# Feed-forward stage: scaling of h, the sum with the residual rows and the layer-norm shift moved to GpSimd, h and its scales in two buffers

**Trace summary.** The page is one execution under the profiler, slowest core; times in us unless marked ns, Lnnn a source line. Parts: engine busy times, 40 slices in busy tenths (PEclk is TensorE's granted clock), DMA queues, the critical chain, the costliest instruction groups (busy, mean ns, idle before and its releaser), DMA issues.

```text
span 1858.1 us, 31698 instructions
## 1 busy us (share of the span) xinstructions
PE 1740.7 (94%) x11050; PEld 1476.5 (79%) x11050; DVE 1327.3 (71%) x2976; ACT 835.9 (45%) x1457; POOL 1091.6 (59%) x877
## 2 busy tenths in 40 slices
PE   4999999999979999999999999697899999999985
PEld 3888888888879999999999998584566666666663
DVE  4566666667536666666666632758899999999973
ACT  5332333432146666666666511453444444444442
POOL 2344444554478989898898711101466666666674
PEclk9999999999979999999999999798999999999997
DMA  3001111113366565665656593410000000000000
GB/s 125 12 24 47 35 35 35 35 35 112 120 215 214 198 215 189 207 206 192 212 201 217 202 360 141 156 46 1 1 1 12 1 12 13 1 12 12 12 1 23
DMA packets 53569, 180.67 MB, mean 97 GB/s; under 512 B 7414, under 2 KB 27510, under 8 KB 38358
## 3 DMA queue, kind: packets, MB, share of 16 engines
q1 hardware_dynamic: 46982, 161.49, 25.6%
q0 software_dynamic: 6480, 17.83, 2.6%
HBM read 155.96 MB, written 24.42 MB: 97 GB/s over the span
## 4 chain that ended last, share of the span: by engine, by line
PE 36%; DVE 23%; issue 9%; POOL 2%; DMA 1%; ACT 0%; DVEq 0%; POOLq 0%; SPq 0%; ACTq 0%
DVE scores_left L2198 6%; PE up_ps L1490 4%; DVE best L2192 3%; PE y_ps L1512 3%; PE y_ps L1508 3%; PE y_ps L1510 3%; PE up_ps L1493 3%; PE up_ps L1492 3%; PE gate_ps L1490 2%; PE gate_ps L1493 2%; PE gate_ps L1492 2%; DVE own_ps L2230 2%; DVE up_ps L1717 2%; PE up_ps L1544 2%; PE gate_ps L1544 2%
## 5 line engine op out<-in xcount | busy, mean ns | idle before, releaser
L1773 POOL TENSOR_TENSOR up_lo<-up_raw,up_hi 128x1024 fp32r<-128x1024 f32 x120 | 284.0, 2395 | 3.2 <-ACT up_hi L1580 3.1
L1712 DVE SCALAR_TENSOR_TENSOR silu<-tanh,gate_ps 128x512 f32<-128x512 f32 x120 | 82.5, 688 | 129.5 <-ACT tanh L1626 129.5
L2421 POOL TENSOR_SCALAR hm<-hm 128x704 f32<-128x704 f32 x32 | 63.2, 1975 | 156.0 <-ACT hm L2686 156.0
L1490 PE MATMUL up_ps<-x_hi,up_hi 128*128 128x256 f32 x480 | 142.3, 297 | 6.2 <-DVE h_lo L1665 3.8
L1780 POOL TENSOR_TENSOR down_lo<-down_raw,down_hi 128x2048 fp32r<-128x2048 f32 x30 | 138.5, 4616 | 0.7
L1508 PE MATMUL y_ps<-down_hi,h_hi 128*128 128x256 f32 x480 | 138.5, 289 | 0.0
L1490 PE MATMUL gate_ps<-x_hi,up_hi 128*128 128x256 f32 x480 | 135.7, 283 | 1.5 <-DVE x_lo L1659 1.5
L1493 PE MATMUL up_ps<-x_hi,up_lo 128*128 128x256 f32 x480 | 135.8, 283 | 0.0
L1512 PE MATMUL y_ps<-down_hi,h_lo 128*128 128x256 f32 x480 | 135.7, 283 | 0.0
L1510 PE MATMUL y_ps<-down_lo,h_hi 128*128 128x256 f32 x480 | 135.5, 282 | 0.0
L1492 PE MATMUL up_ps<-x_lo,up_hi 128*128 128x256 f32 x480 | 135.4, 282 | 0.0
(11 more groups left out here) (424 smaller groups left out, 5290.0 us busy)
## 6 DMA issues: line engine op xcount, KB each, us to landing
up_raw<-in_gupT SPq DMA_DIRECT2D x66, 1024.0 KB, 5.2
down_raw<-in_downT SPq DMA_DIRECT2D x33, 1024.0 KB, 4.9
y_back<-by_token SPq DMA_DIRECT2D x8, 1024.0 KB, 5.3
xs<-dispatch SPq DMA_DIRECT2D x30, 260.0 KB, 2.7
up_one<-in_gupT SPq DMA_DIRECT2D x6, 1024.0 KB, 7.3
xT<-in_xT SPq DMA_DIRECT2D x8, 512.0 KB, 3.7
xin<-in_x SPq DMA_DIRECT2D x8, 512.0 KB, 3.4
up_two<-in_gupT SPq DMA_DIRECT2D x4, 1024.0 KB, 7.2
```

The source lines that it names most:

```text
L1490: nc.tensor.matmul(out, up_hi[:, m, cols], x_hi[:, d, :], start=(d == 0), stop=False)
L1773: nc.gpsimd.tensor_tensor(up_lo[:, tiles, :], up_raw[:, n * G * PIECE:(n + 1) * G * PIECE].rearrange("p (m n) -> p m n", m=G), up_hi[:, ti ...
```

**Starting point.**

| What | us |
|---|---|
| median of three runs | 1860.08 |
| profiled execution, its own time | 1859.84 |
| its span on the chip | 1858.1 |
| one slot of the full pipeline (VectorE's first instructions at 1583.05 and 1599.95) | 16.9 |
| busy in 1580 to 1660: VectorE / TensorE / GpSimd / ScalarE | 80.00 / 79.59 / 55.39 / 38.05 |
| busy in 1800 to 1820: VectorE / TensorE / GpSimd / ScalarE | 12.69 / 15.62 / 12.86 / 6.82 |
| time from the end of the attention's last masking (1786.97) to the end | about 71 |

**Task.**

```python
def fp4_quant_dequant(x):                  # blocks of 16 along the last dim
    scale = jnp.max(jnp.abs(xb), axis=-1, keepdims=True) / 6.0
    scale = jnp.maximum(scale, 1e-12)
    q = _GRID[searchsorted(_MID, jnp.abs(xb / scale))] * jnp.sign(xb / scale) * scale

def _L1_ffn_ref(x, w_gate, w_up, w_down):  # x 4x1024x256, inner width 704
    gate, y = fp4_linear(x, w_gate), fp4_linear(x, w_up)
    return fp4_linear(jax.nn.silu(gate) * y, w_down)

x = _layernorm(x + _L1_attn_ref(x, ...))   # scores 1024x1024, top 32 of each row kept
x = _layernorm(x + _L1_ffn_ref(x, ...))
```

**Modification.** Part 3 of `scale_h` (the product of h with its inverse scales), the sum of y with the residual rows, the variance's epsilon and the shift leave VectorE. GpSimd does the product, the sum and the layer-norm scalars; ScalarE first copies y from PSUM to SBUF (`take_y`). The scaled h (`ha`) and `hscale` have two buffers. In slots in which tile t-1 has no attention left, GpSimd issues `scale_h(e)` ahead of the last rounding step of tile e-1, otherwise at the end of the slot. ScalarE's `keep_hx` waits for all transposes of the slot before its first copy.

```diff
             def scale_h(t, part):                            # VectorE
                 if part == 0:
                     dve.wait_ge(h_done, t * 2 + 2)
-                    if t:
-                        dve.wait_ge(hq_done, t)
+                    if t >= 2:
+                        dve.wait_ge(hq_done, t - 1)
...
-                op = scaled(part, h[:, :], ha[:, :], hscale[:, :], hover, FF)
-                op.then_inc(h_scaled if part == 3 else h_step, 1)
+                op = scaled(part, h[:, :], None, hscale[:, t % 2, :], hover, FF)
+                op.then_inc(h_step, 1)
...
-                if feeds(0):
-                    scale_h(e, 3)
...
-                if feeds(2):
-                    centre(y, s)
...
+            def add_y(t):                                    # GpSimd
+                pool.wait_ge(y_taken, t + 1)
+                if t >= 2:
+                    pool.wait_ge(finished, t - 1)
+                nc.gpsimd.tensor_tensor(pre[:, t % 2, :], y_kept[:, :], g.rows[:, t, :],
+                                        ALU.add).then_inc(y_added, 1)
+            def spread(t):
+                ...
+                nc.gpsimd.tensor_tensor(vare[:, :], mv[:, 1:2], eps[:, :], ALU.add).then_inc(spread_step, 1)
+                nc.gpsimd.tensor_tensor(shift[:, s:s + 1], mv[:, 0:1], minus_one[:, :], ALU.mult)...
+                nc.gpsimd.tensor_tensor(rstd[:, s:s + 1], vare[:, :], g.neg_half[:, 0:1], ALU.pow)...
+                nc.gpsimd.tensor_tensor(shift[:, s:s + 1], shift[:, s:s + 1], rstd[:, s:s + 1], ALU.mult)...
+            def scale_h(t):
+                pool.wait_ge(h_step, t * 3 + 3)
+                nc.gpsimd.tensor_tensor(by_block(ha[:, t % 2, :]), by_block(h[:, :]), spread_out(hover, P, FF // QB),
+                                        ALU.mult).then_inc(h_scaled, 1)
...
             def one(t, e, attends, feeds):                   # GpSimd
...
+                if feeds(2):
+                    add_y(e - 2)
                 if feeds(1):
                     round_h(e - 1, 1)
                     round_h(e - 1, 2)
+                ahead = feeds(0) and not attends(1)
+                if ahead:
+                    scale_h(e)
                 if attends(3):
                     spread_attended(t - 3)
                 if feeds(1):
                     round_h(e - 1, 3)
                 if feeds(2):
                     spread(e - 2)
+                if feeds(0) and not ahead:
+                    scale_h(e)
...
             def keep_hx(slot):                               # ScalarE
+                act.wait_ge(x_turned, x_sets(slot) + 1)
                 if has_h:
-                    act.wait_ge(h_turned, h_no + 1)
...
-                act.wait_ge(x_turned, x_sets(slot) + 1)
...
+            def take_y(t):
+                act.wait_ge(y_full, t + 1)
+                if t:
+                    act.wait_ge(y_added, t)
+                nc.scalar.copy(y_kept[:, :], y_ps).then_inc(y_taken, 1)
```

More of the change, by code:

```diff
@@ L2086, in stage_attention_and_ffn @@
         xs, xm, xq, xscale, xqT = g.ffn["xs4"], g.ffn["xm"], g.ffn["xq"], g.ffn["xscale"], g.ffn["xqT"]
[L2087 to L2090, removed]
+        hm, hq, hscale = g.ffn["hm"], g.ffn["hq"], g.ffn["hscale"]
+        tanh, h, pre = g.ffn["tanh4"], sb("h4", [P, FF]), g.ffn["pre4"]
+        ha, hqT = g.ffn["ha"], sb("hqT", [P, NKF, P])
+        stats, mv = sb("stats4", [P, 6]), sb("mv4", [P, 2])
+        y_kept, hover = sb("y_kept", [P, DM]), sb("hover", [P, FF // QB])
         vare, rstd, pause = sb("vare4", [P, 1]), sb("rstd4", [P, 2]), sb("pause4", [P, 1])
@@ L2122, in stage_attention_and_ffn @@
         xa = own_ps[:, 0:DM]
-        xover, hover = own_ps[:, DM:DM + DM // QB], own_ps[:, DM + DM // QB:cut]
+        xover = own_ps[:, DM:DM + DM // QB]
         largest = own_ps[:, cut:cut + FF // QB]
-        mv = own_ps[:, cut + FF // QB:cut + FF // QB + 2]
         scored, scores_in = sem("scored"), sem("scores_in")
@@ L2134, in stage_attention_and_ffn @@
         w_turned, w_kept = sem("w_turned"), sem("w_kept")
-        x_step, h_step, pool_step, ln_step = sem("x_step"), sem("h_step"), sem("pool_step4"), sem("ln_step4")
+        x_step, h_step, pool_step, stats4_done = sem("x_step"), sem("h_step"), sem("pool_step4"), sem("stats_done4")
         x_scaled, xq_done, x_turned, xT_done = sem("x_scaled"), sem("xq_done"), sem("x_turned"), sem("xT_done")
@@ L2139, in stage_attention_and_ffn @@
         x_size, h_size = sem("x_size"), sem("h_size")
-        h_scaled, hq_done, h_turned, hT_done = sem("h_scaled"), sem("hq_done"), sem("h_turned"), sem("hT_done")
-        y_full, y_added, var_ready, rstd_done = sem("y4_full"), sem("y_added"), sem("var_ready4"), sem("rstd_done4")
+        h_scaled, hq_done, hT_done = sem("h_scaled"), sem("hq_done"), sem("hT_done")
+        y_full, y_added, y_taken = sem("y4_full"), sem("y_added"), sem("y_taken")
+        mv4_done, spread_step = sem("mv_done4"), sem("spread_step4")
         shift_done, finished, stored = sem("shift_done4"), sem("finished4"), sem("stored4")
@@ L2285, in times_up @@
                 dve.wait_ge(silu_done, t * 2 + a + 1)
+                if t:
+                    dve.wait_ge(h_scaled, t)
                 nc.vector.scalar_tensor_tensor(out=h[:, a * HALF:(a + 1) * HALF], in0=tanh[:, a, :], scalar=0.5,
@@ L2292, in finish @@
                 if part == 0:
[L2293 to L2297, removed]
-                elif part == 1:
[L2299 to L2314, removed]
+                    dve.wait_ge(y_added, t + 1)
+                    nc.vector.bn_stats(stats[:, :], pre[:, s, :]).then_inc(stats4_done, 1)
+                elif part == 1:
+                    dve.wait_ge(stats4_done, t + 1)
+                    if t:
+                        dve.wait_ge(shift_done, t)
+                    nc.vector.bn_aggr(mv[:, :], stats[:, :]).then_inc(mv4_done, 1)
             def one(t, e, attends, feeds):
@@ L2323, in one @@
                     search(t, 0)
-                if feeds(2):
-                    finish(y, s, 0)
                 if attends(1):
@@ L2338, in one @@
                 if feeds(2):
-                    finish(y, s, 1)
+                    finish(y, s, 0)
                 if feeds(-1):
@@ L2346, in one @@
                 if feeds(2):
-                    finish(y, s, 2)
+                    finish(y, s, 1)
                 if feeds(-1):
                     round_x(x, 3)
-                if feeds(2):
-                    finish(y, s, 3)
                 if attends(1):
@@ L2409, in select @@
                                         ALU.mult).then_inc(selected, 1)
-            def spread(t):
-                pool.wait_ge(var_ready, t + 1)
+            def add_y(t):
+                pool.wait_ge(y_taken, t + 1)
                 if t >= 2:
                     pool.wait_ge(finished, t - 1)
-                nc.gpsimd.tensor_tensor(rstd[:, t % 2:t % 2 + 1], vare[:, :], g.neg_half[:, 0:1],
-                                        ALU.pow).then_inc(rstd_done, 1)
+                nc.gpsimd.tensor_tensor(pre[:, t % 2, :], y_kept[:, :], g.rows[:, t, :],
+                                        ALU.add).then_inc(y_added, 1)
+            def spread(t):
+                s = t % 2
+                pool.wait_ge(mv4_done, t + 1)
+                if t >= 2:
+                    pool.wait_ge(finished, t - 1)
+                nc.gpsimd.tensor_tensor(vare[:, :], mv[:, 1:2], eps[:, :], ALU.add).then_inc(spread_step, 1)
+                nc.gpsimd.tensor_tensor(shift[:, s:s + 1], mv[:, 0:1], minus_one[:, :],
+                                        ALU.mult).then_inc(spread_step, 1)
+                pool.wait_ge(spread_step, t * 3 + 2)
+                nc.gpsimd.tensor_tensor(rstd[:, s:s + 1], vare[:, :], g.neg_half[:, 0:1],
+                                        ALU.pow).then_inc(spread_step, 1)
+                pool.wait_ge(spread_step, t * 3 + 3)
+                nc.gpsimd.tensor_tensor(shift[:, s:s + 1], shift[:, s:s + 1], rstd[:, s:s + 1],
+                                        ALU.mult).then_inc(shift_done, 1)
+            def scale_h(t):
+                pool.wait_ge(h_step, t * 3 + 3)
+                nc.gpsimd.tensor_tensor(by_block(ha[:, t % 2, :]), by_block(h[:, :]), spread_out(hover, P, FF // QB),
+                                        ALU.mult).then_inc(h_scaled, 1)
             def round_h(t, part):
+                a = ha[:, t % 2, :]
                 if part == 0:
@@ L2424, in round_h @@
                 if part == 1:
-                    nc.gpsimd.tensor_tensor(ha[:, :], ha[:, :], hm[:, :], ALU.add).then_inc(pool_step, 1)
+                    nc.gpsimd.tensor_tensor(a, a, hm[:, :], ALU.add).then_inc(pool_step, 1)
                 elif part == 2:
-                    nc.gpsimd.tensor_tensor(ha[:, :], hm[:, :], ha[:, :], ALU.subtract).then_inc(pool_step, 1)
+                    nc.gpsimd.tensor_tensor(a, a, hm[:, :], ALU.subtract).then_inc(pool_step, 1)
                 else:
@@ L2431, in round_h @@
```

(23 more changed lines are left out.)

**Predicted.** VectorE was taken to bound full slots, with TensorE the limit at once after the change. Full slots -8, last slots +16.5 and last tile +1.5 us gave +10 us: 1869 us, range 1855 to 1879.

**Effect.** New time over old: 1.0076, so slower.

The changed kernel took 1874.39 us (median of four runs, 1873.26 to 1874.84) against 1860.05 us: 1.0076 times the time before, 95% interval 1.0064 to 1.0088. It is slower by 14.3 us.

The account below looks back on a forecast made before the run.

Parts of the forecast that it names:

- VectorE leaves the limit and TensorE takes its place: Full slots of 16.9 us: about 1.6 us leaves VectorE, TensorE limits at once, 0.3 us a slot gained, about -8 us.
- the measure of TensorE's hidden waits: Full slots: gate group 1.29 us against 1.20 for up products elsewhere; four groups a slot let TensorE give back 0.3 us.
- The last slots lose, because hq waits behind the next tile's scaling: Last slots: transposes wait some 3.7 us more; about 4.5 us lost in each of four slots, 3 in the first, +16.5 us.
- The forecast of the last slots: Last slots and very last tile: +16.5 us for the delayed transposes, +1.5 us for the last tile.
- GpSimd's slower work adds about 1.5 us at the last tile: Very last tile: about 1.5 us more, for the slower product and y's copy and sum on two engines.
- The way to the other side that was named: TensorE hides more waiting: full slot 16.2 us, 18 us saved, last slots lose only 10, about 1852 us; faster 0.18.

**Why the time went the forecast way, and by more.**

**The main cause.** The change made the kernel 14.3 us slower because in the last slots GpSimd, which takes its instructions in order, scales tile e before it finishes the rounding of tile e-1. With only this order undone (scaling always at the end of the slot, all else as changed) the kernel took 1852.0 us against 1874.39, and 1859.62 for the kernel before on the same chip: that one placement costs 22.4 us and turns a gain into a loss.

**"VectorE leaves the limit and TensorE takes its place" was right; its size was not.** The forecast took 1.6 us of a 16.9 us slot off VectorE, by the lengths of the moved instructions; its busy time fell by less, from 1327.3 to 1288.4 us in the whole run, 1.2 us for each of the 32 tiles. Of that the forecast gave back 0.3 us a slot, 8 us in all, since TensorE would be the limit at once. The slot fell by 0.55 to 16.35, and the last masking ended 14.2 us earlier. That GpSimd does not set the slot now was tested, though the chain of waits lies on it there: with GpSimd relieved by 7.8 us in every 80 (its clamp on 64 of 704 columns) the slot stayed at 16.35 and the kernel at 1874.39 us (one run). TensorE, shown as busy without a break, is what is left; no run relieved it. The step that failed is the measure of TensorE's hidden waits. It was read from one gate group, 1.29 us in a full slot against 1.20 for an up group elsewhere. Its 1.29 us are no sign of a wait for VectorE: it takes as long in a last slot of the kernel before, where VectorE has room (1798.63 to 1799.92), and still takes 1.29 in the full slots after the change. The time lay in three other places: the second gate group (1.31 to 1.19 us), the second up group (1.28 to 1.18) and the transposes of x, which had waited for VectorE (0.92 to 0.65 from those of h): 0.12 + 0.10 + 0.27 = 0.49 of the 0.55.

**"The last slots lose, because hq waits behind the next tile's scaling" was right.** The wait is in the chain: rounding ready at 1795.65 us, 3.79 us of waiting for VectorE's reciprocal, the scaling, 1.15 us for the attention's layer norm, which stands there in two of the slots with either order, and hq at 1802.02. From the end of the rounding to the start of hq the changed kernel needs 4.7, 6.4, 5.0 and 4.1 us in the four slots, 20.2 in all; with the order undone it needs 1.2, 1.2, 0.1 and 0.1, 2.5 in all. The difference of 17.7 us is near the forecast 16.5, which had the transposes and the first copy in it too. Measured as the forecast had it, from the end of VectorE's xq to the transposes of h, the delay is 4.6, 4.6 and 3.4 us in the three of these slots that still round x, against 3.7.

**The term that was missing is TensorE's clock.** The forecast of the last slots was +18 us with the last tile; they lost 28.5 (99.6 us from the last masking to the end, against 71.1). TensorE, idle for 3.3 to 7.3 us ahead of each set of transposes, ran at a mean granted clock of 0.74 in 1800 to 1840 us, where it was 0.90 and 0.91 before. Of the two levels, 2.4 and 1.2 GHz, the lower one made what it touched 1.7 to 1.9 times as long: six transposes took 1.54 us against 0.87, the down products 5.0 to 5.6 us against 3.02 at full clock. The kernel before lost some of this too, with down products of 4.71 us in two of its last slots. Over the last five tiles the transposes of h and the down products take 33.3 us after the change and 25.7 before: 7.6 us of the 10.5 by which the forecast of the last slots fell short. When TensorE was given products without a use during those waits, with GpSimd's order as changed, the granted clock stayed at 1.00 and the kernel took 1863.44 us: 11 us came back, some of which the kernel before had lost as well. The Trainium skill, on the page "TensorE: Matmul & The Clock Gate", section "HAM oscillation — how this bites in real kernels", describes a kernel that falls back to the slow clock in each round because it waits between its bursts. The trace agrees, with waits of 3.3 to 7.3 us for GpSimd where that kernel waits for a DMA.

**The two effects are not a plain sum.** The order costs 22.4 us, and 11 of the changed kernel's time return with the clock alone, but the kernel without the scaling ahead still has down products of 4.4 to 4.7 us. Each run tells what its own edit is worth.

**"GpSimd's slower work adds about 1.5 us at the last tile" came near.** The scaling takes 1.39 us there against 0.87 on VectorE, 0.5 more, and from the end of the last down product to the end the changed kernel needs 9.1 us (from 1863.3) against 7.9 before (from 1850.2), 1.2 more, with y's copy and sum in it: 1.7 in all. The sum alone takes 0.73 us against 0.41. The Trainium skill, "GPSIMD Engine Reference", section "When to use GPSIMD", calls elementwise work with two inputs about twice as slow there; measured here, the factors are lower, 1.6 and 1.8.

**The way to the other side that was named** was that TensorE hides more waiting than was read, with a full slot of 16.2 us and 18 us saved, while the last slots lose only 10. Its first half came near (16.35 us, 14.2 saved); the second did not.

**The total was closer than its parts.** The full slots won 6.2 us more than the 8 forecast, and the last slots lost 10.5 more than the 18. The two misses have opposite signs, and that the sum came out 4.3 us from the forecast +10 is in part luck.

**What was ruled out, and what stays open.** That the loss is y's longer way (copy on ScalarE, sum on GpSimd ahead of the rounding) is ruled out as the main cause: with the order undone and that way untouched, 22.4 us are gone, and with the sum moved behind the rounding as well the kernel took 1851.08 us, 0.9 less, which is within the noise. With the order undone the last slots still need about 4.8 us more than before (1847.9 - 1771.95 = 75.95 us from the last masking to the end, against 71.13). How this divides between y's way, the slower scaling and ScalarE's wait for all transposes before its first copy was not tried.

**What to carry to other kernels.**

In a pipeline of in-order engines the slots that fill and drain need a look of their own: an order that costs nothing while other work hides it can stand on the chain where that work has ended. Do not issue the next tile's work ahead of a step that another engine already waits for, unless its inputs are there by then. When a change makes TensorE wait for several microseconds between bursts, count its transposes and products at the lower clock too; and to see what a "fully busy" TensorE can give back, measure start to start of every group in the slot, not of one.

**What was not expected of the hardware.**

Work without a use made the kernel faster: 25 added products of 128x512 on TensorE took 11 us off. The clamp with one input on GpSimd (1.97 us for 128x704) is slower than the sum of two inputs of the same size (1.69 us) and than the product with a spread scale (1.39 us).
